# Bilinear interaction on eight cores: input loads issued with at most two transfers of about 1 MB under way, later weight chunks in pairs

## What was changed

The buffers of `w` become one tile, chunks 2 to 7 are loaded two at a time, and SyncE waits for an earlier load to land before it issues the next, so that about two loads of 1 MB are under way. The stores come behind the last load in the same queue, as before. What waits for a chunk of `w` now waits for its pair.

```diff
-        w_raw = [sb(f"w_raw{r}", [2 * D, W_COLS]) for r in range(W_RAWS)]
+        w_raw = sb("w_raw", [2 * D, CHUNKS, W_COLS])
...
-            for n in range(TILES):
-                if n < VECTOR_SPLITS:
-                    load_w(n)
-                load_x(n)
-            for c in range(VECTOR_SPLITS, W_RAWS):
-                load_w(c)
+            def load_w_pair(c):
+                sp.dma_start(w_raw[:, c:c + 2, :],
+                             w[c:c + 2, :, :].rearrange("c p n -> p c n")).then_inc(pair_loaded[c // 2], 16)
+
+            load_w(0)
+            load_x(0)
+            load_w(1)
+
+            sp.wait_ge(x_loaded[0], 16)
+            load_x(1)
+
+            sp.wait_ge(raw_loaded[1], 16)
+            load_x(2)
+
+            sp.wait_ge(x_loaded[1], 16)
+            load_x(3)
+
+            sp.wait_ge(x_loaded[2], 16)
+            load_w_pair(2)
+
+            sp.wait_ge(x_loaded[3], 16)
+            load_w_pair(4)
+
+            sp.wait_ge(pair_loaded[1], 16)
+            load_w_pair(6)
...
-                    act.wait_ge(raw_loaded[c % W_RAWS], 16 * (c // W_RAWS + 1))
+                    act.wait_ge(raw_loaded[c] if c < VECTOR_SPLITS else pair_loaded[c // 2], 16)
```

More of the change, by code:

```diff
@@ L46, in bilinear_interaction_kernel @@
     XT_STEPS = 5
-    W_RAWS = CHUNKS
     W_CHUNKS = 2
@@ L131, in bilinear_interaction_kernel @@
         x_loaded = [sem(f"x_loaded{t}") for t in range(TILES)]
-        raw_loaded = [sem(f"raw_loaded{r}") for r in range(W_RAWS)]
+        raw_loaded = [sem(f"raw_loaded{c}") for c in range(VECTOR_SPLITS)]
+        pair_loaded = [sem(f"pair_loaded{k}") for k in range(CHUNKS // 2)]
         w_hi_ready = sem("w_hi_ready")
@@ L160, in w_halves @@
             a, b = place_of(c, field)
-            return (w_raw[c % W_RAWS][own:own + D, start:start + b - a],
+            return (w_raw[own:own + D, c, start:start + b - a],
                     w_sb[c % W_CHUNKS][own:own + D, a:b], w_sb[c % W_CHUNKS][other:other + D, a:b])
@@ L189, in load_w @@
             def load_w(c):
-                sp.dma_start(w_raw[c % W_RAWS][:, :], w[c, :, :]).then_inc(raw_loaded[c % W_RAWS], 16)
-            for n in range(TILES):
-                if n < VECTOR_SPLITS:
-                    load_w(n)
-                load_x(n)
-            for c in range(VECTOR_SPLITS, W_RAWS):
-                load_w(c)
+                sp.dma_start(w_raw[:, c, :], w[c, :, :]).then_inc(raw_loaded[c], 16)
+            def load_w_pair(c):
[16 more added lines that the diff above has]
+            load_w_pair(6)
             for s in range(STEPS):
```

## What the kernel has to compute

```python
# x: (2048, 32, 64) float32;  W: (496, 64, 64) float32
i_idx, j_idx = jnp.triu_indices(nf, k=1)
v_i = feature_emb[:, i_idx, :]
v_j = feature_emb[:, j_idx, :]
proj = jnp.einsum('bpd,pde->bpe', v_i, bilinear_W)
return proj * v_j
```

## Where the time went without the edit

| | before |
|---|---|
| median of 3 runs | 125.53 us (125.39 to 125.68) |
| profiled execution, its own time | 125.32 us |
| span of the slowest core in it | 123.5 us (cores: 121.6 to 123.5) |
| busy PE, DVE, ACT, POOL | 72%, 68%, 69%, 44% |
| bytes moved by the DMA engines | 40.87 MB: 8.26 read, 32.51 written |
| time of the packets, share of 16 engines | 91.8% |
| issue to landing, median: `x`, `w`, store | 13.5, 19.7, 5.9 us |

### Its profile

How to read it: one execution, slowest core, us unless ns; L and a number is a source line. 1 busy time by engine, 2 the same in 40 slices (tenths; PEclk the granted TensorE clock), 3 DMA queues, 4 the chain that set the end, 5 groups by cost and what they waited for, 6 DMA issues and landing times.

```text
span 123.5 us, 1606 instructions; the slowest of 8 cores (121.6 to 123.5 us)
## 1 busy us (share of the span) xinstructions
PE 88.9 (72%) x492; PEld 77.2 (63%) x492; DVE 83.7 (68%) x131; ACT 84.7 (69%) x160; POOL 54.4 (44%) x62
## 2 busy tenths in 40 slices
PE   0002659978999499969985999599679995997000
PEld 0001358667898499959975898499569993874000
DVE  0070494777899558978994699599925995899100
ACT  4333933867999968998997989799957995730000
POOL 2002032280259827782898168928772577000000
PEclk9999999999999959999998599999977999999965
DMA  2999999999999699999999999989999999794994
GB/s 40 297 277 313 324 332 323 341 319 429 365 365 355 244 411 365 357 342 350 347 342 352 370 357 339 334 342 329 373 360 393 350 337 352 280 391 165 424 378 175
DMA packets 6345, 40.87 MB, mean 331 GB/s; under 512 B 704, under 2 KB 704, under 8 KB 5824
## 3 DMA queue, kind: packets, MB, share of 16 engines
q1 hardware_dynamic: 6336, 40.77, 91.8%
HBM read 8.26 MB, written 32.51 MB: 330 GB/s over the span
## 4 chain that ended last, share of the span: by engine, by line
PE 54%; ACT 14%; issue 9%; DMA 6%; DVE 5%; POOL 3%; DVEq 0%; SPq 0%; POOLq 0%; ACTq 0%
PE slot L331 42%; PE turn_bank L315 12%; DMA x_sb<-x 6%; DVE stage L373 5%; ACT xT L275 4%; ACT w_sb L285 3%; ACT xT L274 3%; ACT xT L272 2%; POOL x_parts L226 2%; ACT x_parts L262 2%; POOL w_sb L236 1%; DVEq L108 0%; SPq L190 0%; POOLq L235 0%; ACTq L269 0%
## 5 line engine op out<-in xcount | busy, mean ns | idle before, releaser
L373 DVE TENSOR_TENSOR stage<-slot,x_sb 128x928 f32<-128x928 f32 (+16 forms) x124 | 78.1, 684 | 19.5 <-PE slot L331 18.2
L331 PE MATMUL slot<-w_sb,xT 128*128 128x512 f32 (+9 forms) x368 | 80.2, 365 | 12.2 <-issue 6.0
L331 PEld LDWEIGHTS slot<-w_sb,xT 128*128 128x128 f32 x368 | 62.3, 207 | 20.5 <-issue 8.5
L236 POOL TENSOR_TENSOR w_sb<-w_raw,w_sb 64x864 fp32r<-64x864 f32 (+23 forms) x24 | 29.9, 1248 | 21.9 <-issue 16.2
L226 POOL TENSOR_TENSOR x_parts<-x_sb,x_parts 128x256 f32<-128x256 f32 x32 | 23.7, 746 | 27.4 <-ACT x_parts L262 25.9
L315 PE MATMUL turn_bank<-ident,x_parts 128*128 128x128 f32 x124 | 21.2, 298 | 12.4 <-POOL x_parts L226 12.4
L272 ACT CAST xT<-turn_bank 128x512 fp32r<-128x512 f32 (+1 forms) x32 | 18.2, 569 | 16.9 <-PE turn_bank L315 16.9
L315 PEld LDWEIGHTS turn_bank<-ident,x_parts 128*128 128x128 f32 x124 | 15.8, 152 | 15.4 <-issue 10.7
L285 ACT CAST w_sb<-w_raw 64x992 fp32r<-64x992 f32 (+30 forms) x31 | 19.0, 618 | 3.7 <-DMA w_raw<-w 3.0
L274 ACT CAST xT<-turn_bank 64x512 fp32r<-64x512 f32 (+1 forms) x32 | 18.3, 570 | 0.4
L275 ACT CAST xT<-turn_bank 64x512 fp32r<-64x512 f32 (+1 forms) x32 | 18.1, 566 | 0.4
## 6 DMA issues: line engine op xcount, KB each, us to landing
out<-stage SPq DMA_DIRECT2D x32, 992.0 KB, 5.9
x_sb<-x SPq DMA_DIRECT2D x4, 1024.0 KB, 13.5
w_raw<-w SPq DMA_DIRECT2D x8, 496.0 KB, 19.7
```

The source lines that it names most:

```text
L236: nc.gpsimd.tensor_tensor(low, raw, high.bitcast(fp32), ALU.subtract).then_inc(w_lo_by_pool, 1)
L331: done = nc.tensor.matmul(slot[number % SLOTS][:, m * BANK + lo:m * BANK + hi], stacked[:, h, r:r + ROWS], w_sb[c % W_CHUNKS][:, a + lo:a ...
L373: done = nc.vector.tensor_tensor(stage[:, s % STAGES, a:b].rearrange("b (p e) -> b p e", e=E), slot[number % SLOTS][:, m * BANK:m * BANK + ...
```

## Forecast, written ahead of the run

It took compute as much as bytes to set the end, with the start of compute counting. Tile 0 1.0 us earlier, less about 0.6 us for the hole and tile 1, gave 0.4 us gained: 125.1 us, range 123.9 to 126.6 us.

## Timing with the edit

Change in run time: +2.9%.

The kernel became slower: 129.38 us (median of 4 runs, 128.73 to 130.07) against 125.46 us for the kernel before on the same chip, a ratio of 1.029 with a 95% interval of 1.024 to 1.034.

The account below looks back on a forecast made before the run.

Parts of the forecast that it names:

- Tile 0 would land 1.0 us earlier: Start of loads: without loads behind w 1, about 1.0 us of the 1.4 us spent on 0.39 MB comes back.
- The end is set by compute as much as by bytes: Whole span: SyncE waits 9.1 us for VectorE, DMA is 0.66 busy near the end, so the start of compute counts.
- The idle DMA time at 110 to 115 us would take the hole in: Near the end: 1.7 us of idle DMA time can take in most of the hole's delay to the stores.
- A hole of 1 to 2 us early, and later waits that cost little: Loads: early hole of 1 to 2 us, later waits leave 1 MB under way; hole and tile 1 lose about 0.6 us.
- Behind x 0, w 1 would keep the DMA engines busy for 1.9 us: When x 1 is issued, after x 0 has landed, only w 1 is left in the queues: 0.51 MB or 1.9 us.
- the first step: Start of loads: tile 0 gets about 1.0 us back from 0.39 MB said to belong to later loads.
- The late stores cost nothing: Stores: delayed by the hole, but starting at 20.62 us behind loads anyway; idle DMA time can take most in.
- The way to the other side: Slower case: every wait leaves a hole, tile 1 after 15.2 us, last loads 3 us later, 126.6 us; slower by over 0.2%: 0.33.
- The lag before data flow: Loads: about 2 us before data flow, read from the first window (0.41 of 5 us), basis of the hole's estimate.

## Afterwards

### Why the prediction was wrong

The prediction was 125.1 us, 0.4 us faster than before, in a range of 123.9 to 126.6 us; the kernel took 129.38 us, 1.029 of the time of before. The main cause of the measured outcome is that two loads of 1 MB under way do not keep the queues full, and that the transfers set the end of this kernel, so that what is not moved early is missing at the end. With the waits between the loads taken out and all else kept, the kernel took 1.000 of the time of before; with one more transfer under way and five of the six waits kept, 1.001; as changed, it took 1.029.

- *Tile 0 would land 1.0 us earlier.* It was used at 9.21 us, 9.19 before: the term is 0. The 0.39 MB that had moved beyond w 0 and x 0 were charged to the loads behind w 1, but they were w 1 itself: in the kernel before, the first packet of x 1 starts at 9.51 us. In the kernel after, where only w 0, x 0 and w 1 had been issued by then, the core moved nearly as much: 0.82 MB to 5 us and 247 GB/s for 5 us, 2.06 MB by 10 us, which is all three loads.
- *The end is set by compute as much as by bytes, so an earlier start of compute counts.* This premise failed. It rested on the 9.1 us in which SyncE waited for VectorE. In the kernel before, on its slowest core, all 30 stores behind the first two were issued when an earlier store landed, and each wait for VectorE had ended before that. Compute was not what the stores waited for, and 1.0 us gained at the start would not have reached the end.
- *The idle DMA time at 110 to 115 us would take the hole in.* This is the step that turned the sign. That stretch was read as transfers waiting for compute. On that core from 110 us on, SyncE waited for stores only (7.3 us for earlier stores before an issue, none for VectorE). The idle time lies here (windows of one microsecond; the last two columns are the DMA share and GB/s):

```profile
112.00:113.00 1.00, 0.87 (x5) 0.56 (x4) 1.00 (x3) 0.00 (x0) 0.00 (x0) 1.00 0.35 127
113.00:114.00 1.00, 0.48 (x3) 0.11 (x1) 1.00 (x2) 0.00 (x0) 0.00 (x0) 1.00 0.08 32
```

Two stores, issued at 106.2 and 108.6 us, had moved nearly all their data, and SyncE issued the next, whose data VectorE had finished at 109.9 us, only when the earlier one was seen to land, at 113.3 us. It is a hole of the same kind as that of the loads, made by the limit of two stores under way, and no room for other work. It was not general either: on three other cores the DMA share of that stretch was 0.93 to 1.01. After the change the slowest core had 0.71 there (0.66 before), with the compute done 1.3 us earlier: no idle time was taken in. The stores carried the missing bytes to the end: the last store was issued 3.6 us later.

- *A hole of 1 to 2 us early, and later waits that cost little, 0.6 us lost in all to the hole and to tile 1.* The length of the hole was about right: on the slowest core almost nothing moved from 10.0 to 11.5 us. Its price was not. With the first wait alone (x 1 behind x 0), the kernel took 1.020 of the time of before, about 2.5 us. The later waits are not cheap by themselves: with x 1 issued early and only they kept, it took 1.024, and the hole came at 14 us. The two prices do not add up to the 1.029 of all waits together. From 15 to 25 us the loads of the changed kernel moved 277 and 311 GB/s where 330 and 332 had been moved, and in all 1.44 MB were missing by 30 us, 4.1 us at 345 to 351 GB/s.
- *Behind x 0, w 1 would keep the DMA engines busy for 1.9 us.* It kept them busy for about 1.0 us after x 1 was issued, until about 10.2 us, since much of w 1 had moved before; these are the same bytes that the first step had counted as a gain.
- *The late stores cost nothing.* Right: the kernel before with its first store held back to 26.8 us took 0.999 of its time.
- *The way to the other side: every wait leaves a hole, tile 1 lands after 15.2 us, the last loads 3 us later, and the time becomes 126.6 us.* Tile 1 was used at 16.05 us and the last load landed 3.2 us later, as it says. But a long stretch near zero (about 1.5 us or more) shows behind the first wait only, and on half of the cores; later the rate dips without standing still (on the slowest core 210 to 254 GB/s in the lowest microseconds from 15 to 30 us). The cost was 3.9 us and not 1.1: the end absorbed none of the loss.

The lag before data flow was taken from the first five microseconds, about 2 us, of which 0.74 us lie before the first load is issued. For the load that mattered it can be seen directly: on the slowest core x 1 was issued at 9.21 us and moved data from about 11.5 us, 2.3 us later. The Trainium skill, "DMA: Bandwidth & Descriptors", section "Latency and other measured facts", gives about 600 ns from issue to the first byte for transfers issued from SyncE. This trace does not agree: with w 1 still moving until about 10.2 us and the other cores loading, it was 2.0 to 2.4 us on four cores and 0.9 to 1.0 us on the other four, and the measurement decides.

What stays open: with the first wait alone, the slowest core moves 283 to 287 GB/s behind the hole at a DMA share of 0.96 to 0.98, although all loads have been issued; with three transfers under way and no hole, the slowest core moves 306 to 337. All eight cores are slow in the first case, also one without a hole and one that had moved 354 GB/s just before. So it is not shown that a core's own queue has to run empty for this, nor why the rate stays low.

### What to carry to other kernels

Where the transfers fill the span, pacing loads by waits is free only if what is left under way outlasts the time from a landing seen to the data of the next load; here two transfers of 1 MB did not, and three did. Even then nothing was gained (1.001). Before an idle stretch is counted on to absorb a delay, read what the issuing queue waited for in that very stretch, and of several waits the one that ended last before each issue, not a sum over the whole span. When a kernel reads first and then writes, compare the bytes moved by the end of the loads: that sum told the two groups of kernels apart.

### What the runs showed of the hardware

A high DMA share does not mean full speed. Where the first wait alone was kept, the loads of the slowest core moved 283 to 287 GB/s from 15 to 25 us with all loads issued, against 306 to 337 with three transfers under way, at nearly the same DMA share (0.96 to 0.98 against 0.97 to 1.01). The busy share alone does not show this loss; GB/s does.

Stores moved faster than loads. In the kernel before, the rate rose when the loads gave way to the first stores (core 4):

```profile
26.00:28.00 2.00, 1.46 (x9) 1.14 (x8) 1.28 (x3) 1.24 (x3) 1.48 (x3) 1.00 0.99 327
28.00:30.00 2.00, 1.94 (x15) 1.73 (x13) 1.34 (x2) 1.43 (x3) 0.08 (x1) 1.00 1.05 440
30.00:32.00 2.00, 1.63 (x10) 1.45 (x11) 1.59 (x3) 1.95 (x4) 0.00 (x0) 1.00 1.01 425
```

The Trainium skill, "HBM Reference", section "Specifications (TRN2)", gives each core about 358 GB/s when both cores of a memory domain stream. The loads of this core, at 313 to 332 GB/s from 10 to 25 us, lie below that; the 425 to 440 GB/s of these 4 us lie above it, with every core at 383 to 398 GB/s in the window from 30 to 35 us, when only stores are left, and the measurement decides.
